# Unit-matrix matmuls in TensorE's waits while the first narrow attention layer fills its pipeline

## The chip, the cores and the metric

The kernel runs on one core of a Trainium2 chip. The metric is the device time of one execution in microseconds (us). Instructions run on five engines, each with its own queue: TensorE (PE; its weight loads are shown as PEld), VectorE (DVE), ScalarE (ACT), GpSimd (POOL) and SyncE (SP), which issues the DMAs. The engines meet only through semaphores. TensorE's clock has two levels, 1.2 and 2.4 GHz; the profile calls them a granted clock of 0.50 and 1.00.

## The reference

32 batches of 128 tokens with 128 features pass through four layers, all in float32: L0 (layer norm, wide self-attention, wide cross-attention, gated feed-forward), L1 (the narrow text attention that the change touches, then a feed-forward), L2 (wide cross-attention) and L3 (narrow cross-attention). The touched part is the attention of L1, with 16 heads of 8 features:

```python
q = (x @ Wq + bq).reshape(B, Tx, HEADS, HEAD_DIM).transpose(0, 2, 1, 3)
k = (xf @ Wk + bk).reshape(B, Txf, HEADS, HEAD_DIM).transpose(0, 2, 1, 3)
v = (xf @ Wv + bv).reshape(B, Txf, HEADS, HEAD_DIM).transpose(0, 2, 1, 3)
scores = jnp.einsum('bhqd,bhkd->bhqk', q * SCALE, k)
probs = jax.nn.softmax(scores, axis=-1)
attn = jnp.einsum('bhqk,bhkd->bhqd', probs, v)
out = attn.transpose(0, 2, 1, 3).reshape(B, Tx, D)
out = out @ Wo + bo
```

## The kernel before

The layers run one after the other as stages: L0's two attentions, its feed-forward, `text_attention` (L1), L1's feed-forward, and L2 and L3 together. Each stage writes out by hand what every engine does, in order, and ends with a barrier of all engines. The rows x, the turned context, the unit matrix `ident` and L1's weights lie on chip when `text_attention` begins.

`text_attention` is a pipeline over steps t from -5 to 34, one batch per step, written out without a loop. Its parts work on different batches in one step. TensorE's order in a step is: scores for the row maxima of batch t+2 (`scores_for_max`, L1014), interleaved with scores less the maxima of batch t (`scores_less_max`, L1026); the transposed maxima (`turn_maxima`, L1047); the weighted values of batch t-1 (`weigh`, L1058); the rest of both scores; the transpose of the rows of batch t+5 (`turn`, L1069); the end of earlier batches (`turn_back_and_out`, L1080 and L1085); and the projections to q and k of batch t+4 and to v of batch t+1 (`project`, L1091, L1092, L1095). A part is left out where its batch does not exist, so at steps below zero little stands between one wait and the next: steps -5 to -3 hold only `turn` and `project`, steps -2 and -1 also the scores of batches 0 and 1.

What TensorE waits for in these steps:

- `turn` and `project` share one PSUM bank, `a_bank`. Each waits until ScalarE has copied out what the other left there (`a_empty`; L1131 copies the turned rows to `hoT`, L1146 copies q and k to `qk`).
- `scores_for_max` of batch b waits for GpSimd (`parts_ready`), which spreads q and k of the batch into `q_part` and `k_apart`: four instructions on L1231, then two on L1234.
- There are three score banks for the four groups of heads, so the fourth group waits for VectorE's first maximum (`max_ready`, L1175).

`keep_clock(nc, to, ident, count)` (L131) issues `count` matmuls of the unit matrix by itself into a place in PSUM that nobody reads before it is written again. Each stage calls it once with ten at its start, ahead of its other TensorE work.

Of the kernel before, what the change touches and what calls it, by code (L numbers as in the profile page):

```python
# [126 lines left out]
def keep_clock(nc, to, ident, count):  # L127


    for _ in range(count):  # L130
        nc.tensor.matmul(to, ident[:, :], ident[:, :], start=True, stop=True)  # L131
# [802 lines left out]
def text_attention(nc, N, x, dst, ctxT, ident, quad_mask, waits):  # L934
# [12 lines left out]
    def real(b):  # L947
        return 0 <= b < BATCHES
# [8 lines left out]
    with ExitStack() as ctx:  # L957
# [20 lines left out]
        t_banks = ctx.enter_context(nc.psum_tensor(f"{N.name}_t_banks", [TOKENS, T_BANKS, GROUP, TOKENS], FP32))  # L978
# [13 lines left out]
        def s_bank(b, g):  # L992
            return s_banks[:, (4 * b + g) % S_BANKS, :, :]

        def t_nth(b, g):
            return 4 * b + T_ORDER.index(g)

        def t_bank(b, g):
            return t_banks[:, t_nth(b, g) % T_BANKS, :, :]

        @block.tensor
        def _(pe):
            keep_clock(nc, s_banks[:, 0, 0, :], ident, START_COUNT)
            for semaphore, value in waits:
                pe.wait_ge(semaphore, value)

            def scores_for_max(b, g, h):
                part = slice(QUAD * g, QUAD * (g + 1))
                if h == 0:
                    if g == 0:  # L1010
                        pe.wait_ge(parts_ready, b + 1)
                    if 4 * b + g >= S_BANKS:
                        pe.wait_ge(max_ready, 4 * b + g + 1 - S_BANKS)
                last = nc.tensor.matmul(s_bank(b, g)[:, 2 * (1 - h):2 * (1 - h) + 2, :],  # L1014
                                        q_part[part, b % 4, h, :], k_apart[part, b % 4, 2 * h:2 * h + 2, :],
                                        start=True, stop=True, tile_position=(QUAD * g, 0))
                if h == 1:
                    last.then_inc(s_full, 1)

            def scores_less_max(b, g, j):  # L1020
                part = slice(QUAD * g, QUAD * (g + 1))
                if j == 0:
                    pe.wait_ge(b_empty, nth_b["mT", b - 1])
                    if t_nth(b, g) >= T_BANKS:
                        pe.wait_ge(exp_ready, t_nth(b, g) + 1 - T_BANKS)
                last = nc.tensor.matmul(t_bank(b, g)[:, j, :], k_apart[part, b % 4, j, :],  # L1026
                                        q_part[part, b % 4, j // 2, :],
                                        start=True, stop=True, tile_position=(QUAD * g, 0))
                if j == GROUP - 1:
                    last.then_inc(t_full, 1)  # L1030

            def both_scores(t, s_groups, t_groups):
                for h in range(2):
                    if real(t + 2):
                        for g in s_groups:
                            scores_for_max(t + 2, g, h)
                    if real(t):
                        for j in (2 * h, 2 * h + 1):
                            for g in t_groups:
                                scores_less_max(t, g, j)  # L1040

            def turn_maxima(t):
                b = t + 1
                pe.wait_ge(max_ready, 4 * b + 4)
                if nth_b["mT", t] > 1:
                    pe.wait_ge(b_empty, nth_b["mT", t] - 1)
                nc.tensor.transpose(b_bank[:, 0, :], maxima[:, b % 2, :, :, :].rearrange("p g j d -> p (g j d)"),  # L1047
                                    ident[:, :]).then_inc(b_full, 1)

            def weigh(t):  # L1050
                b = t - 1
                pe.wait_ge(exp_ready, 4 * b + 4)
                pe.wait_ge(a_empty, nth_a["PV", t] - 1)
                for half in range(2):
                    for e in range(2):
                        for c in range(4):
                            pair = 4 * half + c
                            last = nc.tensor.matmul(a_bank[QUAD * c:QUAD * (c + 1), half, :],  # L1058
                                                    v[:, b % 2, pair, :, :].rearrange("p e k -> p (e k)")
                                                    [:, QUAD * e:QUAD * (e + 1)],  # L1060
                                                    exps[:, b % 2, 2 * pair + e, :],
                                                    start=e == 0, stop=e == 1, tile_position=(0, QUAD * c))
                last.then_inc(a_full, 1)

            def turn(t):
                if nth_a["turn", t] > 1:
                    pe.wait_ge(a_empty, nth_a["turn", t] - 1)
                if real(t + 5):
                    last = nc.tensor.transpose(a_bank[:, 0, :], x[:, t + 5, :], ident[:, :])  # L1069
                if real(t - 2):  # L1070
                    pe.wait_ge(b_empty, nth_b["D", t - 1])
                    last = nc.tensor.transpose(a_bank[:, 1, :], rows_o[:, :, :].rearrange("p h d -> p (h d)"),
                                               ident[:, :])
                last.then_inc(a_full, 1)

            def turn_back_and_out(t):
                pe.wait_ge(b_empty, nth_b["D", t] - 1)
                if real(t - 3):
                    pe.wait_ge(a_empty, nth_a["turn", t - 1])
                    last = nc.tensor.matmul(b_bank[:, 2, :], hoT[:, (t - 1) % 2, 1, :], N.wo[:, :],  # L1080
                                            start=True, stop=True)
                if real(t - 1):
                    pe.wait_ge(a_empty, nth_a["PV", t])
                    for half in range(2):
                        last = nc.tensor.transpose(b_bank[:, half, :], weighed[:, half, :], ident[:, :])  # L1085
                last.then_inc(b_full, 1)

            def project(t):
                pe.wait_ge(a_empty, nth_a["qkv", t] - 1)
                if real(t + 4):  # L1090
                    nc.tensor.matmul(a_bank[:, 0, :], N.wq[:, :], hoT[:, (t - 1) % 2, 0, :], start=True, stop=True)  # L1091
                    last = nc.tensor.matmul(a_bank[:, 1, :], N.wk[0:N.kv_rows, :], ctxT[0:N.kv_rows, t + 4, :],  # L1092
                                            start=True, stop=True)
                if real(t + 1):
                    last = nc.tensor.matmul(a_bank[:, 2, :], ctxT[0:N.kv_rows, t + 1, :], N.wv[0:N.kv_rows, :],  # L1095
                                            start=True, stop=True)
                last.then_inc(a_full, 1)

            for t in STEPS:
                both_scores(t, (0, 1), (2, 3))  # L1100
                if ("mT", t) in nth_b:
                    turn_maxima(t)
                if ("PV", t) in nth_a:
                    weigh(t)
                both_scores(t, (2, 3), (0, 1))
                if ("turn", t) in nth_a:
                    turn(t)
                if ("D", t) in nth_b:
                    turn_back_and_out(t)
                if ("qkv", t) in nth_a:  # L1110
                    project(t)
# [1328 lines left out]
```

## Time and profile before

| what | value |
|---|---|
| three runs: median, lowest, highest | 1678.29, 1677.02, 1679.84 us |
| profiled execution, its own time | 1682.89 us |
| span of the profile, first to last instruction | 1681.2 us |
| mean granted clock of TensorE | 0.982 |
| busy share of PE, DVE, ACT, POOL | 97%, 74%, 70%, 42% |

1.7 us of the profiled execution lie around its span. In the page's forty slices of 42 us the granted clock is shown as 9 (0.9 or more) in all but two; the slice that holds the start of `text_attention` shows 7, and a later one 8. A matmul in float32 stands in the profile as two records, so ten matmuls are counted as x20. Starts are in us from the beginning of the span.

### The profile page before, as it was taken

Reading aid. Unit: us, or ns where it says so; the run is one execution under the profiler, and the core shown is the slowest. Engines: PE = TensorE matmul, PEld = TensorE weight load, DVE = VectorE, ACT = ScalarE, POOL = GpSimd, SP = SyncE. Lnnn points to the kernel's source line nnn. Section 1 sums busy time; section 2 is a strip of 40 time slices with the busy share of each in tenths; the row PEclk is TensorE's granted clock in tenths of the full one; section 3 lists DMA queues with packets and bytes.
Section 4 is the critical chain, followed back from the end, with each engine's and each line's share of the span. In section 5 each row is a group of like instructions: output and inputs, shape, how many; then the busy total and the mean of one; then the engine's idle time right before and its main releaser. Section 6 shows DMA issues by size and latency. Waiting matters only on the chain. (4 is left out here: it accounts for less than half of the span.)

```text
span 1681.2 us, 47955 instructions
## 1 busy us (share of the span) xinstructions
PE 1627.3 (97%) x16432; PEld 1351.8 (80%) x16432; DVE 1248.1 (74%) x2406; ACT 1176.6 (70%) x3648; POOL 712.9 (42%) x1045
## 2 busy tenths in 40 slices
PE   7999999999999999989989998988999999999997
PEld 6888888888888888879868887877888888888876
DVE  5777777777777777757647775655888888888884
ACT  4777777777777777753336665445888888888886
POOL 3444444454444444423244442633343434343440
PEclk9999999999999999999979999998999999999999
DMA  6777667788667776740000000014444444444440
GB/s 186 200 198 186 185 184 195 208 209 217 188 186 182 200 185 186 188 125 1 0 2 3 3 3 2 0 52 126 121 140 125 134 128 131 131 128 133 126 131 8
DMA packets 225245, 211.60 MB, mean 126 GB/s; under 512 B 19474, under 2 KB 222804, under 8 KB 225108
## 3 DMA queue, kind: packets, MB, share of 16 engines
q1 hardware_dynamic: 225108, 209.92, 45.3%
q8 instruction: 67, 1.10, 0.3%
q14 instruction: 70, 0.57, 0.1%
HBM read 109.72 MB, written 100.14 MB: 125 GB/s over the span
## 5 line engine op out<-in xcount | busy, mean ns | idle before, releaser
L907 POOL TENSOR_TENSOR L_probs<-L_probs,L_inv_sum 128x1024 f32<-128x1024 f32 x128 | 242.8, 1897 | 87.6 <-DVE L_inv_sum L803 87.6
L691 ACT ACTIVATE L_probs<-L_scores,L_neg_max 128x128 f32<-128x128 f32 x512 | 183.2, 387 | 133.9 <-DVE L_neg_max L783 133.9
L777 DVE TENSOR_REDUCE L_row_max<-L_scores 128x8 f32<-128x1024 f32 x128 | 156.1, 1220 | 41.6 <-PE L_scores L549 41.6
L2104 POOL TENSOR_TENSOR L2L_w_probs<-L2L_w_probs,L2L_w_inv_sum 128x1024 f32<-128x1024 f32 x64 | 121.4, 1897 | 125.0 <-DVE L2L_w_inv_sum L1907 124.8
L809 DVE STREAM_TRANSPOSE L_squares<-L_probs 128x1024 f32<-128x1024 f32 x125 | 152.9, 1224 | 0.3 <-POOL L_probs L907 0.3
L549 PE MATMUL L_scores<-L_kT,L_qT 64*128 64x128 f32 x2048 | 131.8, 278 | 0.9 <-ACT L_kT L680 0.9
L1175 DVE TENSOR_REDUCE L_maxima<-L_s_banks 128x4 f32<-128x512 f32 x128 | 87.7, 687 | 57.5 <-PE L_s_banks L1014 57.4
L600 PE MATMUL L_ring<-L_probsT,L_v 128*64 128x128 f32 x2048 | 126.6, 276 | 3.2 <-issue 1.3
L549 PEld LDWEIGHTS L_scores<-L_kT,L_qT 64*128 64x128 f32 x2048 | 119.4, 188 | 12.5 <-ACT L_oT L680 8.1
L600 PEld LDWEIGHTS L_ring<-L_probsT,L_v 128*64 128x64 f32 x2048 | 110.5, 137 | 23.2 <-issue 19.1
L793 DVE TENSOR_REDUCE L_sums<-L_probs 128x8 f32<-128x1024 f32 x64 | 78.1, 1220 | 65.2 <-ACT L_probs L698 65.2
L1671 ACT ACTIVATE L2L_w_probs<-L2L_scores,L2L_w_neg_max 128x128 f32<-128x128 f32 x256 | 90.7, 372 | 43.3 <-DVE L2L_w_neg_max L1871 43.3
L691 ACT ACTIVATION_READ_ACCUMULATOR L_probs<-L_scores,L_neg_max 128x1 f32 x512 | 115.7, 226 | 0.0
L680 ACT ACTIVATE L_oT<-L_ring 128x512 f32<-128x512 f32 x128 | 76.6, 600 | 39.3 <-PE L_ring L600 39.3
L1860 DVE TENSOR_REDUCE L2L_w_row_max<-L2L_scores 128x8 f32<-128x1024 f32 x64 | 76.7, 1198 | 28.9 <-PE L2L_scores L1426 28.9
L1682 ACT ACTIVATE L2L_n_probs<-L2L_scores,L2L_n_neg_max 128x128 f32<-128x128 f32 x256 | 90.9, 378 | 5.1 <-DVE L2L_n_neg_max L1877 4.7
L1231 POOL TENSOR_SCALAR L_k_apart<-L_qk,quad_mask 128x128 f32<-128x128 f32 x128 | 55.7, 451 | 88.9 <-ACT L_qk L1146 88.9
L680 ACT ACTIVATE L_kT<-L_ring 128x512 f32<-128x512 f32 x128 | 76.8, 600 | 19.0 <-PE L_ring L557 19.0
L2080 POOL TENSOR_TENSOR L2L_n_x_bias<-L2L_n_rows_h,bias_L 128x128 f32<-128x128 f32 x32 | 14.6, 456 | 177.8 <-DVE x L1956 177.6
L680 ACT ACTIVATE L_qT<-L_ring 128x512 f32<-128x512 f32 x128 | 76.3, 596 | 16.2 <-PE L_ring L557 11.2
L1119 ACT ACTIVATE L_exps<-L_t_banks 128x512 f32<-128x512 f32 x128 | 69.4, 596 | 20.6 <-PE L_t_banks L1026 20.6
L1660 ACT ACTIVATE L2L_n_probsT<-L2L_ring 128x512 f32<-128x512 f32 x128 | 70.5, 613 | 17.5 <-PE L2L_ring L1453 17.4
(232 smaller groups left out, 4587.1 us busy)
## 6 DMA issues: line engine op xcount, KB each, us to landing
L_relay<-L_squares SPq DMA_DIRECT2D x125, 512.0 KB, 3.4
L_probsT<-L_relay SPq DMA_DIRECT2D x500, 128.0 KB, 3.6
L2L_relay<-L2L_w_squares SPq DMA_DIRECT2D x62, 512.0 KB, 3.2
L2L_w_probsT<-L2L_relay SPq DMA_DIRECT2D x248, 128.0 KB, 2.9
out_x<-x SPq DMA_DIRECT2D x32, 64.0 KB, 2.7
L0a_wq<-in_L_xattn_Wq SPq DMA_DIRECT2D x2, 256.0 KB, 3.0
L0a_wk<-in_L_xattn_Wk SPq DMA_DIRECT2D x2, 256.0 KB, 3.7
L0a_wv<-in_L_xattn_Wv SPq DMA_DIRECT2D x1, 512.0 KB, 6.4
```

The source lines that it names most:

```text
L549: last = nc.tensor.matmul(scores[:, s, r, i, :], q[part, i, at.n % 2, :], k[part, i, at.n % 2, :], start=True, stop=True, tile_position=(h ...
L600: last = nc.tensor.matmul(to[WIDE * r:WIDE * (r + 1), TOKENS * i:TOKENS * (i + 1)], v[:, at.n % 2, WIDE * h:WIDE * (h + 1)], probsT[:, at. ...
L680: nc.scalar.activation(to, src, ACT.Copy).then_inc(emptied["act"], 1)
L691: done = nc.scalar.activation(slot_probs(at, 0)[:, n, :], scores[:, 0, r, i, :], ACT.Exp, scale=layer_of(at).scale, bias=neg_max[:, n:n + ...
L777: nc.vector.tensor_reduce(row_max[:, s, :], slot(s), AX.X, ALU.max).then_inc(max_ready[s], 1)
L793: nc.vector.tensor_reduce(sums[:, :, 1, :], slot_probs(at, 1).rearrange("p (r i) k -> p r i k", r=2), AX.X, ALU.add).then_inc(sum_ready, 1)
L809: nc.vector.transpose(squares[:, at.n % 2, :, SLOT_HEADS * s:SLOT_HEADS * (s + 1), :] .rearrange("p j h a -> p h j a"), slot_probs(at, s). ...
L907: nc.gpsimd.tensor_tensor(to, to, inv_sum[:, :, s, :].unsqueeze(3) .to_broadcast([TOKENS, 2, GROUP, TOKENS]), ALU.mult).then_inc(divided, 1)
L1175: nc.vector.tensor_reduce(maxima[:, b % 2, g, :, 0:1].rearrange("p j d -> p (j d)"), s_bank(b, g), AX.X, ALU.max, negate=True).then_inc(ma ...
L1671: done = nc.scalar.activation(w_slot(at, 0)[:, h, :], scores[:, 0, r, i, :], ACT.Exp, scale=W.scale, bias=w_neg_max[:, h:h + 1], accum_out ...
L1682: done = nc.scalar.activation(n_slot(at, 0)[:, h, :], scores[:, 0, r, i, :], ACT.Exp, scale=N.scale, bias=n_neg_max[:, h:h + 1], accum_out ...
L2104: nc.gpsimd.tensor_tensor(to, to, w_inv_sum[:, :, s, :].unsqueeze(3) .to_broadcast([TOKENS, 2, GROUP, TOKENS]), ALU.mult).then_inc(w_divid ...
```

## The change

Three calls of `keep_clock` are added inside TensorE's program of `text_attention`: three unit-matrix matmuls ahead of the wait for `parts_ready` of batches 0 and 1; two ahead of `turn` and two ahead of `project` at every step below zero. They go to the last of the three banks `t_banks`, whose first real use is at step 0, later in TensorE's own order. `turn` runs at steps -5 to -1 and `project` at steps -4 to -1, so 2 x 5 + 2 x 4 + 3 x 2 = 24 matmuls of 128x128 are added. No other engine's program, and no wait, changes.

```diff
@@ -1008,6 +1008,8 @@
                 if h == 0:
                     if g == 0:
+                        if b < 2:
+                            keep_clock(nc, t_banks[:, T_BANKS - 1, 0, :], ident, 3)
                         pe.wait_ge(parts_ready, b + 1)
@@ -1063,6 +1065,8 @@
             def turn(t):
+                if t < 0:
+                    keep_clock(nc, t_banks[:, T_BANKS - 1, 0, :], ident, 2)
                 if nth_a["turn", t] > 1:
                     pe.wait_ge(a_empty, nth_a["turn", t] - 1)
@@ -1086,6 +1090,8 @@
             def project(t):
+                if t < 0:
+                    keep_clock(nc, t_banks[:, T_BANKS - 1, 0, :], ident, 2)
                 pe.wait_ge(a_empty, nth_a["qkv", t] - 1)
```

TensorE's order at the start of the stage before, from the ten opening matmuls (L131) to the second projection to q and k; `L_a_bank` is the shared bank:

```order
L131 MATMUL L_s_banks<-ident 128x128 x10
L1069 MATMUL L_a_bank<-ident,x 128x128 x2
L1091 MATMUL L_a_bank<-L_hoT,L_wq 128x128
L1092 MATMUL L_a_bank<-ctxT,L_wk 128x128
L1069 MATMUL L_a_bank<-ident,x 128x128
L1091 MATMUL L_a_bank<-L_hoT,L_wq 128x128
L1092 MATMUL L_a_bank<-ctxT,L_wk 128x128
```

The same place of TensorE's order now, where the rest of the file has moved down by some lines (L1069 is now L1073, L1091 is L1097, L1092 is L1098):

```order
L131 MATMUL L_s_banks<-ident 128x128 x10
L131 MATMUL L_t_banks<-ident 128x128 x2
L1073 MATMUL L_a_bank<-ident,x 128x128
L131 MATMUL L_t_banks<-ident 128x128 x2
L1073 MATMUL L_a_bank<-ident,x 128x128
L131 MATMUL L_t_banks<-ident 128x128 x2
L1097 MATMUL L_a_bank<-L_hoT,L_wq 128x128
L1098 MATMUL L_a_bank<-ctxT,L_wk 128x128
L131 MATMUL L_t_banks<-ident 128x128 x2
L1073 MATMUL L_a_bank<-ident,x 128x128
L131 MATMUL L_t_banks<-ident 128x128 x2
```

A pair of unit-matrix matmuls now stands ahead of each transpose of rows and of each pair of projections; the first pair stands directly behind the opening ten.

TensorE's order before around the scores of batches 0 and 1 (steps -2 and -1; L1014 writes `s_banks`, L1047 transposes the maxima of batch 0):

```order
L1091 MATMUL L_a_bank<-L_hoT,L_wq 128x128
L1092 MATMUL L_a_bank<-ctxT,L_wk 128x128
L1014 MATMUL L_s_banks<-L_k_apart,L_q_part 128x256 x8
L1069 MATMUL L_a_bank<-ident,x 128x128
L1091 MATMUL L_a_bank<-L_hoT,L_wq 128x128
L1092 MATMUL L_a_bank<-ctxT,L_wk 128x128
L1014 MATMUL L_s_banks<-L_k_apart,L_q_part 128x256 x4
```

The same place of TensorE's order now (L1014 is L1016):

```order
L1097 MATMUL L_a_bank<-L_hoT,L_wq 128x128
L1098 MATMUL L_a_bank<-ctxT,L_wk 128x128
L131 MATMUL L_t_banks<-ident 128x128 x3
L1016 MATMUL L_s_banks<-L_k_apart,L_q_part 128x256 x8
L131 MATMUL L_t_banks<-ident 128x128 x2
L1073 MATMUL L_a_bank<-ident,x 128x128
L131 MATMUL L_t_banks<-ident 128x128 x2
L1097 MATMUL L_a_bank<-L_hoT,L_wq 128x128
L1098 MATMUL L_a_bank<-ctxT,L_wk 128x128
L131 MATMUL L_t_banks<-ident 128x128 x3
L1016 MATMUL L_s_banks<-L_k_apart,L_q_part 128x256 x4
```

Three matmuls now precede the first scores of each of the two batches; the real instructions keep their order.

## Rows read from the trace of the kernel before

**Rows 1.** Busy time by stretch; each engine's us, then PEclk, the granted clock.
```profile
841.50:844.50 3.00, 1.65 (x9) 0.83 (x7) 0.00 (x0) 1.05 (x4) 0.33 (x1) 1.00 0.00 0
844.00:845.00 1.00, 0.61 (x2) 0.42 (x3) 0.00 (x0) 0.28 (x1) 0.83 (x2) 0.91 0.00 0
845.00:846.00 1.00, 0.87 (x4) 0.58 (x3) 0.00 (x0) 0.09 (x1) 1.00 (x4) 0.50 0.06 16
850.00:860.00 10.00, 9.27 (x32) 5.75 (x31) 4.71 (x9) 0.94 (x3) 2.60 (x6) 0.50 0.00 0
865.00:866.00 1.00, 0.96 (x16) 0.65 (x9) 0.53 (x1) 0.00 (x1) 0.00 (x0) 0.85 0.00 0
880.00:890.00 10.00, 9.94 (x178) 8.29 (x182) 6.88 (x17) 6.41 (x16) 4.70 (x11) 1.00 0.01 3
1104.00:1107.00 3.00, 1.50 (x12) 1.14 (x11) 1.45 (x7) 0.00 (x0) 1.73 (x5) 1.00 0.00 0
...
1029.00:1032.00 3.00, 1.66 (x10) 1.26 (x10) 0.89 (x4) 0.68 (x3) 0.00 (x0) 1.00 0.00 0
```

**Rows 2.** TensorE in order of time: start, length, instructions [idle before, releaser].
```profile
3.62 4.61 PE L131 MATMUL L_scores<-ident 128*128 128x128 f32 x20 [3.62 <-PEq L207]
...
839.20 2.47 PE L131 MATMUL L_s_banks<-ident 128*128 128x128 f32 x20 [0.78 <-PEq L2184]
841.50 0.27 PE L1069 MATMUL L_a_bank<-ident,x 128*128 128x128 f32 x1
842.14 0.33 PE L1069 MATMUL L_a_bank<-ident,x 128*128 128x128 f32 x1 [0.37 <-ACT L_hoT L1131]
842.84 0.49 PE L1091 MATMUL L_a_bank<-L_hoT,L_wq 128*128 128x128 f32 x2 [0.37 <-ACT L_hoT L1131]
...
844.02 0.33 PE L1069 MATMUL L_a_bank<-ident,x 128*128 128x128 f32 x1 [0.47 <-ACT L_qk L1146]
844.72 0.73 PE L1091 MATMUL L_a_bank<-L_hoT,L_wq 128*128 128x128 f32 x2 [0.37 <-ACT L_hoT L1131]
...
846.82 2.08 PE L1014 MATMUL L_s_banks<-L_k_apart,L_q_part 32*128 32x256 f32 x10 [0.95 <-POOL L_q_part L1234]
849.68 2.07 PE L1014 MATMUL L_s_banks<-L_k_apart,L_q_part 32*128 32x256 f32 x6 [0.78 <-DVE L_maxima L1175]
851.68 0.47 PE L1069 MATMUL L_a_bank<-ident,x 128*128 128x128 f32 x1
852.52 0.79 PE L1091 MATMUL L_a_bank<-L_hoT,L_wq 128*128 128x128 f32 x2 [0.37 <-ACT L_hoT L1131]
...
853.67 2.08 PE L1014 MATMUL L_s_banks<-L_k_apart,L_q_part 32*128 32x256 f32 x8
...
860.94 0.80 PE L1014 MATMUL L_s_banks<-L_k_apart,L_q_part 32*128 32x256 f32 x2
```

**Rows 3.** The other engines in the same steps, in order of time.
```profile
844.17 1.74 POOL L1231 TENSOR_SCALAR L_k_apart<-L_qk,quad_mask 128x128 f32<-128x128 f32 x4 [4.37 <-ACT L_qk L1146]
...
848.93 1.29 DVE L1175 TENSOR_REDUCE L_maxima<-L_s_banks 128x4 f32<-128x512 f32 x2 [7.59 <-PE L_s_banks L1014]
...
863.17 1.09 ACT L1119 ACTIVATE L_exps<-L_t_banks 128x512 f32<-128x512 f32 x2 [1.57 <-PE L_t_banks L1026]
```

**Rows 4.** TensorE in order of time, step 0's projections and step 1.
```profile
866.33 0.49 PE L1091 MATMUL L_a_bank<-L_hoT,L_wq 128*128 128x128 f32 x2 [0.37 <-ACT L_hoT L1131]
...
867.19 0.48 PE L1014 MATMUL L_s_banks<-L_k_apart,L_q_part 32*128 32x256 f32 x2
...
868.30 0.33 PE L1047 MATMUL L_b_bank<-ident,L_maxima 128*128 128x128 f32 x1
868.56 1.08 PE L1058 MATMUL L_a_bank<-L_exps,L_v 128*32 128x128 f32 x32
869.57 0.48 PE L1014 MATMUL L_s_banks<-L_k_apart,L_q_part 32*128 32x256 f32 x2
...
870.67 0.33 PE L1069 MATMUL L_a_bank<-ident,x 128*128 128x128 f32 x1
```

## The prediction

> **What bounds the kernel now.** I first read the page's table of engines and its slices: TensorE is busy for 97% of the span, at full clock nearly everywhere, and one of the two slices where it is not holds the start of the touched stage. The chain of waits, followed back from the end, does not reach that stage, so I read the stage by itself: busy time by stretches, then TensorE's own rows in order of time, then those of the engines it waits for. The stretches show a filled pipeline in which TensorE is busy 9.94 of 10 us at 2.4 GHz [rows 1]. So once the pipeline runs, every microsecond by which it starts earlier ends the stage earlier, and since stages end at a barrier, the kernel too. The filling is different. TensorE was busy for 1.65 us of the 3 us from 841.5, and then the granted clock fell: the stretch 844 to 845 has 0.91, which is 0.82 us at 1.00 and the rest at 0.50, so the fall lies at 844.82. The stretch 865 to 866 has 0.85, so it rose at 865.30 [rows 1]. For 20.5 us between them TensorE ran at 1.2 GHz, and from 850 to 860 it was busy 9.27 of 10 us: in this stretch the slow TensorE is the bound.
>
> **What the change adds.** 24 unit-matrix matmuls. At 2.4 GHz ten of them hold the queue from 839.20 until the next row at 841.50, so 0.23 us each; at the program's start the same ten took 4.61 us, so I take 0.46 us each for the lower clock [rows 2]. All 24 are 5.5 us at the high and 11.0 us at the low price. Nothing is removed. Each group stands ahead of a wait, so it is hidden as far as that wait lasts, and delays everything behind it in TensorE's queue by the rest.
>
> Place by place, at 2.4 GHz [rows 2]:
> - Ahead of the first `turn` there is no wait: the transpose at 841.50 follows the opening ten. Two matmuls, 0.46 us, are exposed.
> - The second `turn` starts 0.64 us after the first, held by ScalarE's copy. A transpose takes the queue for as long as any 128x128 matmul, 0.23 us; with two more that is 0.69. Exposed: 0.05.
> - `project` starts 0.70 us after `turn` (842.14 to 842.84, held by ScalarE); 0.69 us now fills it. Exposed: 0.
> - `turn` after `project` is held for 1.18 us (842.84 to 844.02); two projections and two unit matmuls are 0.92. Exposed: 0. So this much of the chain moves by 0.51 us in all.
> - The scores of batch 0 wait for GpSimd: `project` at 844.72, scores at 846.82, 2.10 us apart, of which two projections and three unit matmuls take 1.15. Hidden. GpSimd's work begins when ScalarE's copy of q and k is done, 844.17 [rows 3], and moves by the same 0.51: scores of batch 0 at 847.33.
>
> If that holds the clock up, the steps behind it run at 2.4 GHz, and their new lengths are:
> - Step -2. The first maximum began 2.11 us after the scores did (846.82 to 848.93) [rows 2, 3]; two passes of scores one after the other are about 1.7 us of it at 1.2 GHz, which halve, so 1.25. One maximum is 0.65 (1.29 for two) [rows 3], and 0.10 later the held scores go on (848.93 + 0.65 to 849.68) [rows 2, 3]: 2.0 us. From there to `turn` were 2.00 us (849.68 to 851.68), halved 1.0. Then two unit matmuls in front of `turn`, where nothing waits: 0.46. To `project` 0.70 as above, its two projections 0.58 (half of 852.52 to 853.67), three unit matmuls ahead of the scores of batch 1, whose parts GpSimd has long made: 0.69. Sum 5.43, where before 846.82 to 853.67 was 6.85. Step -1 begins at 852.76.
> - Step -1. Again 2.0 and 1.0 for the scores around the maximum, 0.46 exposed, 0.70 to `project`, and 0.86 for its three projections at full clock (866.33 to 867.19) [rows 2, 4]. Sum 5.02, before 7.27 (853.67 to 860.94). Step 0 begins at 857.78.
> - Step 0 has no added matmuls. From step 1, which ran at 2.4 GHz [rows 4]: scores 1.11 (867.19 to 868.30), transposed maxima 0.26, second scores 1.10 (869.57 to 870.67), then 0.70 and 0.86: 4.03. I add 0.45 because the second scores must wait for ScalarE's first exponential (0.55 each, 1.09 for two [rows 3]), which can begin only when the first scores have ended. Sum 4.5, before 6.25 (860.94 to 867.19). Step 1 begins at 862.3 instead of 867.19.
>
> That is 4.9 us earlier. Exposed in it are 0.51 + 0.46 + 0.69 + 0.46 = 2.1 us of unit matmuls; the other 3.4 us lie in waits. Behind it nothing changes: the pipeline is bound by TensorE at full clock. The profiled execution would take 1682.89 - 4.9 = 1678.0. It is 4.6 us above the median of the runs; I take the gain as the same there, since the clock fell because of the stage's own waits: 1678.29 - 4.9 = 1673.4 us.
>
> Bounds, with the clock held. The most: no wait for a maximum in step -1 (0.5) and none for the exponential in step 0 (0.45), which is 5.9. The least: none of the unit matmuls hidden, 3.4 us more on the path, which leaves 1.5. I stay near the upper end because the waits that hide them are rows of their own.
>
> **What is not shown.** No row says how much work keeps the clock up, only examples. From 1104 to 1107 TensorE was busy 1.50 of 3 us and the clock stayed at 1.00; from 1029 to 1032 it was busy 1.66 and the clock fell soon after, as it did here with 1.65 [rows 1]. So a half-idle stretch may go either way. With the change, 841.4 to 846.4 has almost no hole: gaps of at most 0.3 us. One hole is left. Unit matmuls and projections end about 846.4, and the scores of batch 0 start at 847.33: 0.95 us of waiting for GpSimd, followed by scores that use 32 of 128 rows and wait 0.78 us once more for a maximum [rows 2]. This is the place where I expect the clock to fall if it falls.
>
> The Trainium skill has a rule that speaks against this change there: its page "TensorE: Matmul & The Clock Gate", section "A second HAM failure mode: psum-queue depth-cycling", says that short idles between groups of matmuls, if frequent enough, make the clock swing between its levels. The fall at 844.82 after holes of 0.37 to 0.47 us agrees with it [rows 1, 2]; by it the remaining holes could cost the clock as well, which would be the first rival's time in place of 1673.4.
>
> **The rivals.**
> - The clock falls in the remaining hole and rises after about one step. For it: the hole is larger than any before the fall (0.95 against 0.47 us) [rows 2]. Against it: the work ahead of the hole is now dense, and afterwards the matmuls are dense enough to bring the clock back sooner than before. Price: step -1 at 1.2 GHz is its old 7.27 plus 0.92 ahead of `turn` and 0.55 ahead of `project` (0.84 us of gap, 851.68 to 852.52, against 3 x 0.46), 8.7 instead of 5.0. Of the gain 1.2 remains: 1677.1 us.
> - Slower: the unit matmuls do not keep the clock, it falls near 844.8 as before, and from there they run at 0.46 us in a TensorE-bound stretch. 0.51 us were lost ahead of the fall, then 0.92 and 0.55 at step -2, 1.38 ahead of the scores of batch 1, 0.92 and 0.55 at step -1: 4.8 us late, 1683.1. It decides as soon as the low clock lasts for both steps -2 and -1. Against it: the clock was up behind the opening ten, which are the same matmuls, and fell only 3.3 us after them [rows 1, 2].
> - The clock stays up, but little of the added work is hidden or another engine is late next (GpSimd's parts, VectorE's maxima), the lower bound above: 1676.8 us.
>
> **How the numbers follow.** About 0.2%, 3.4 us, is what a measurement of this kernel tells from no change. I give the forecast 0.62 (its own range 1672.0 to 1675.5), the first rival 0.20, the slower one 0.07, the last 0.11. Faster by more than 3.4 us: nearly all of the forecast (0.60), a quarter of the first rival, where the clock comes back within the step (0.05): 0.65. Slower: the slower rival and a little of the first, if the low clock lasts longer than a step: 0.08. Within: 0.27. The range goes from 1671.0, beyond the upper bound of the gain (1672.4) by the scatter of the runs, to 1678.8, which takes in the first and the last rival.
>
> **What would show it.** In the profile after: granted clock 1.00 from 844 to 865 in the place of 0.50; unit-matrix rows of some 0.23 us each between the transposes; the first `turn` 0.46 later than the end of the opening ten; scores of batch 0 still released by GpSimd; steps -2, -1 and 0 of 5.4, 5.0 and 4.5 us; the mean granted clock up by about 20.5 x 0.5 / 1681 = 0.006, from 0.982 to 0.988. The prediction is wrong if the clock falls behind the scores of batch 0, if a group sits on the path where I hid it, or if step 1 begins earlier but the filled pipeline does not.

## The result and the profile after

The changed kernel is faster: 1674.94 us median of 12 runs (1668.30 to 1679.38) against 1680.11 us for the kernel before in the same 12 rounds (1675.54 to 1687.56). The ratio is 0.9962 with a 95% interval of 0.9949 to 0.9975; on 1680 us this is a gain of 6.4 us, with 4.2 and 8.6 as its ends. The two medians differ by 5.2 us. Forecast were a gain of 4.9 us and a median of 1673.4 us, reckoned from 1678.29, the median of the three runs of the kernel before that were known then.

The profiled execution took 1670.54 us (span 1668.8), 12.4 us less than the one before. Of that, 4.8 us are this stage's, as the rows below show. I therefore use one measure throughout, the *filling*: from the start of the stage's opening ten matmuls to the first scores of step 1. Before, it was 839.20 to 867.19, 27.99 us [rows 2, 4].

TensorE in order of time in the kernel after, with the columns of [rows 2] (L1073 is the old L1069, L1016 the old L1014, L1097 the old L1091):

```profile
840.20 2.47 PE L131 MATMUL L_s_banks<-ident 128*128 128x128 f32 x20 [0.78 <-PEq L2190]
842.50 0.61 PE L131 MATMUL L_t_banks<-ident 128*128 128x128 f32 x4
842.95 0.27 PE L1073 MATMUL L_a_bank<-ident,x 128*128 128x128 f32 x1
843.06 0.61 PE L131 MATMUL L_t_banks<-ident 128*128 128x128 f32 x4
843.59 0.33 PE L1073 MATMUL L_a_bank<-ident,x 128*128 128x128 f32 x1
843.75 0.61 PE L131 MATMUL L_t_banks<-ident 128*128 128x128 f32 x4
844.28 0.49 PE L1097 MATMUL L_a_bank<-L_hoT,L_wq 128*128 128x128 f32 x2
...
846.72 0.83 PE L131 MATMUL L_t_banks<-ident 128*128 128x128 f32 x6
848.26 1.13 PE L1016 MATMUL L_s_banks<-L_k_apart,L_q_part 32*128 32x256 f32 x10 [0.71 <-POOL L_q_part L1240]
850.17 1.13 PE L1016 MATMUL L_s_banks<-L_k_apart,L_q_part 32*128 32x256 f32 x6 [0.78 <-DVE L_maxima L1181]
851.23 0.71 PE L131 MATMUL L_t_banks<-ident 128*128 128x128 f32 x4
...
853.73 1.13 PE L1016 MATMUL L_s_banks<-L_k_apart,L_q_part 32*128 32x256 f32 x8
...
858.75 0.48 PE L1016 MATMUL L_s_banks<-L_k_apart,L_q_part 32*128 32x256 f32 x2
...
863.39 0.48 PE L1016 MATMUL L_s_banks<-L_k_apart,L_q_part 32*128 32x256 f32 x2
```

The reader is to see four things. Between the transposes and the projections, where [rows 2] had holes of 0.37 and 0.47 us, unit-matrix rows now stand and the bracket with the wait is gone. The hole ahead of batch 0's scores is still there, 0.71 us, released by GpSimd, and behind it the wait for the maximum, 0.78. Scores that took 2.08 us take 1.13. And step 1 begins 23.19 us after the opening ten did, 4.80 us sooner than before.

Busy time by stretch after, with the columns of [rows 1]:

```profile
845.00:846.00 1.00, 0.97 (x9) 0.78 (x8) 0.00 (x0) 0.54 (x2) 0.39 (x1) 1.00 0.00 0
850.00:860.00 10.00, 9.83 (x82) 7.67 (x82) 5.10 (x11) 1.49 (x5) 3.87 (x10) 1.00 0.00 0
```

The granted clock is 1.00 where [rows 1] has 0.50. The ten microseconds from 850 hold 82 matmul records instead of 32; 22 of the 82 are added unit-matrix records, and the pipeline is further on.

**Where the other 7.6 us of this profile came from.** The next stages' opening tens, before and then after:

```profile
1032.84 1.41 PE L131 MATMUL L1ff_gate<-ident 128*128 128x128 f32 x5 [0.65 <-PEq L957]
1101.94 2.25 PE L131 MATMUL L2L_scores<-ident 128*128 128x128 f32 x18 [0.79 <-PEq L2184]
```

```profile
1029.03 2.47 PE L131 MATMUL L1ff_gate<-ident 128*128 128x128 f32 x20 [0.65 <-PEq L957]
1097.12 2.47 PE L131 MATMUL L2L_scores<-ident 128*128 128x128 f32 x20 [0.79 <-PEq L2190]
```

(Some records of these matmuls are missing in the trace before; the waits ahead of the rows are the same, so their starts can be compared.) L1's attention took 193.64 us before (839.20 to 1032.84) and 188.83 after: the 4.8 us of the filling and nothing else. The stage itself began 1.0 us later in the profile after. L1's feed-forward took 69.10 and 68.09, and the rest up to the end of the span 579.3 and 571.7 (1681.2 - 1101.94 and 1668.8 - 1097.12). What can be seen to differ there is the clock; that it accounts for all of the 7.6 us is not shown. The same two stretches before and then after:

```profile
1020.00:1040.00 20.00, 15.63 (x186) 13.11 (x175) 6.65 (x33) 8.01 (x20) 1.88 (x5) 0.91 0.01 2
1100.00:1180.00 80.00, 69.19 (x572) 56.13 (x571) 48.76 (x92) 46.73 (x149) 29.19 (x42) 0.87 0.30 93
```

```profile
1020.00:1040.00 20.00, 15.33 (x158) 12.78 (x158) 8.50 (x38) 8.68 (x20) 5.41 (x13) 1.00 0.00 1
1100.00:1180.00 80.00, 67.36 (x657) 56.11 (x659) 54.60 (x100) 52.30 (x175) 31.66 (x47) 0.98 0.37 113
```

The mean clock from 1100 to 1180 was 0.87 in the one execution and 0.98 in the other, in code that the change does not touch.

### The profile page after: what moved, and what is told of

It reads as the page before. It is cut to its first block and busy times, and to the rows that moved or that the text cites. A ratio compares the mean times of both kernels' runs of the same rounds, so it can differ in the third digit from the quotient of the medians.

```text
span 1668.8 us, 48051 instructions
## 1 busy us (share of the span) xinstructions
PE 1613.7 (97%) x16480; PEld 1343.5 (81%) x16480; DVE 1247.8 (75%) x2406; ACT 1174.2 (70%) x3648; POOL 712.2 (43%) x1045
```

## The experiments

My theory: the unit matrices keep the clock at 2.4 GHz through the filling, and the stage's real work then runs at the speed of the filled pipeline. Rivals: the first profile's gain was chance; the clock is still lost at the holes that are left; or it is lost anyway and the added work only costs. This is the filling in every profile, with the starts of the opening ten and of step 1's first scores:

| kernel | from | to | filling | granted clock in it |
|---|---|---|---|---|
| before | 839.20 | 867.19 | 27.99 | 0.50 from 845 to 865 |
| before_again | 841.81 | 869.11 | 27.30 | 0.50 from 851 to 867 |
| after | 840.20 | 863.39 | 23.19 | 1.00 |
| after_again | 837.96 | 861.17 | 23.21 | 1.00 |
| after_third | 838.91 | 864.95 | 26.04 | lost twice between 850 and 861 |
| hidden_only | 839.25 | 865.82 | 26.57 | 0.50 from 849 to 862.5 |
| hidden_again | 842.24 | 863.34 | 21.10 | 1.00 |
| holes_filled | 839.19 | 860.97 | 21.78 | 1.00 |
| holes_again | 839.27 | 861.06 | 21.79 | 1.00 |
| early_only | 840.50 | 868.03 | 27.53 | 0.50 from 852 to 872.5 |
| late_only | 840.94 | 867.72 | 26.78 | 0.50 from 850 to 856, once more after it |
| all_ahead | 838.47 | 872.93 | 34.46 | 0.50 from 851 to 875 |
| by_transpose | 842.27 | 870.85 | 28.58 | 0.50 from 852 to 869 |
| transposes_doubled | 838.62 | 861.69 | 23.07 | 1.00 |

In early_only and all_ahead the low clock outlasts the filling, so the measure understates what they lost.

**The changed kernel again (after_again), no edit.**

> The changed kernel once more, unaltered. Measure of the filling: from the opening ten matmuls of the narrow stage to the first scores of step 1, which took 28.0 us before and 23.2 us in the changed kernel's first profile. Theory (the added matmuls keep the clock at 2.4 GHz through the filling, whatever else varies from run to run): 23.2 us again, granted clock 1.00 from 841 to 865. The other 7.6 us by which the first profile was shorter lie in other stages and are chance: the span differs from that profile's 1668.8 us, the timed gain lies near 5 us. Rival (the whole 12.4 us belong to the change): span near 1669 us again.

Measured: filling 23.21 us, span 1670.5 us; ratio 0.9963 (0.9950 to 0.9976). The filling repeats to 0.02 us, 4.78 us less than in the first profile before. The span is 1.7 us longer than the first one, so part of that one's 12.4 us was chance, but not as much as I expected: the timed gain is again 6.2 us, not 5.

**Only the matmuls that lay in waits (hidden_only).**

```diff
-                        if b < 2:
+                        if b == 0:
                             keep_clock(nc, t_banks[:, T_BANKS - 1, 0, :], ident, 3)
             def turn(t):
-                if t < 0:
+                if t in (-4, -3):
```

> 15 of the 24 added matmuls: only those that lay in waits (turn at steps -4 and -3, project at steps -4 to -1, the three ahead of batch 0's scores). Left out: two ahead of the first turn, two each ahead of turn at -2 and -1, three ahead of batch 1's scores. Theory (the clock holds by what fills the waits; the nine only lengthen the path): filling 0.46+0.46+0.69+0.46 = 2.1 us shorter than 23.2, so 21.1 us, and 2 us faster than the changed kernel. Rival (the nine are needed as well, since the hole ahead of batch 0's scores is behind them in order and the rest is too thin): the clock falls somewhere between 848 and 858, filling 23 to 27 us.

Measured: ratio 0.9959 (0.9945 to 0.9972), filling 26.57 us: in the profiled execution the clock fell. TensorE around the fall, then the granted clock:

```profile
846.88 1.13 PE L1016 MATMUL L_s_banks<-L_k_apart,L_q_part 32*128 32x256 f32 x10 [0.73 <-POOL L_q_part L1240]
848.79 2.00 PE L1016 MATMUL L_s_banks<-L_k_apart,L_q_part 32*128 32x256 f32 x6 [0.78 <-DVE L_maxima L1181]
```

```profile
848.00:849.00 1.00, 0.22 (x4) 0.21 (x4) 0.95 (x2) 0.00 (x0) 1.00 (x4) 0.94 0.00 0
849.00:850.00 1.00, 1.00 (x5) 0.82 (x6) 0.34 (x2) 0.00 (x0) 0.42 (x1) 0.50 0.00 0
```

It fell directly behind the two holes of 0.73 and 0.78 us, at the place that the prediction's first rival named, though in the kernel that has fewer matmuls than the one it was written for. The rival's number came out; whether the nine missing matmuls or the holes were to blame was left to the next runs.

**The same kernel again (hidden_again), no edit.**

> The version with 15 hidden matmuls again. In its first profile the clock fell at 848.9 and the filling took 26.6 us, yet its timed gain was as large as the changed kernel's. Theory (its holes are large enough to lose the clock in some executions and not in others): filling 21 us without a fall, or about 26 with one; either is in line, but 21 would settle it. Rival (it loses the clock always, and its timed gain comes from another stage): a fall near 849 again.

Measured: filling 21.10 us, just the forecast of the theory, without a fall. The same instructions with the same two holes:

```profile
849.88 1.13 PE L1016 MATMUL L_s_banks<-L_k_apart,L_q_part 32*128 32x256 f32 x10 [0.73 <-POOL L_q_part L1240]
851.78 1.12 PE L1016 MATMUL L_s_banks<-L_k_apart,L_q_part 32*128 32x256 f32 x6 [0.78 <-DVE L_maxima L1181]
```

The second row is 1.12 us long instead of 2.00. So with these two holes the clock was lost in one execution and kept in the other, and the nine matmuls are 2.09 us of pure path when it holds (23.19 - 21.10; forecast 2.1).

**The changed kernel a third time (after_third), no edit.**

> The changed kernel a third time, as partner of the next run on the same chip. Theory: clock 1.00 through the filling, 23.2 us, timed gain near 6 us. Rival (two profiles held by chance): a fall behind batch 0's scores, filling over 25 us.

Measured: ratio 0.9962 (0.9945 to 0.9979), filling 26.04 us. The rival came: this time the full change lost the clock too, and regained it and lost it again:

```profile
838.00:850.00 12.00, 9.70 (x76) 8.08 (x74) 3.78 (x7) 3.08 (x7) 5.70 (x15) 1.00 0.00 1
850.00:851.00 1.00, 1.00 (x7) 1.00 (x7) 0.92 (x2) 0.00 (x0) 0.00 (x0) 0.67 0.00 0
851.00:853.00 2.00, 2.00 (x12) 2.00 (x11) 0.00 (x0) 0.50 (x2) 0.00 (x0) 0.50 0.00 0
853.00:854.00 1.00, 1.00 (x7) 0.84 (x8) 0.00 (x0) 0.16 (x1) 0.74 (x2) 0.62 0.00 0
857.00:858.00 1.00, 1.00 (x6) 1.00 (x7) 1.00 (x2) 0.00 (x0) 0.00 (x0) 0.58 0.00 0
```

The fall at 850 comes while TensorE is busy without a break; the holes lie just before it, as in hidden_only. The low clock lasted 6.8 us here, in two pieces, against 13.7 us in hidden_only, which lacks the matmuls ahead of `turn` in steps -2 and -1 and ahead of batch 1's scores; that these made the difference is likely, from one execution each. It is the first rival's course, but not its price: against the profiles that held, the loss cost 2.85 us (26.04 - 23.19), where the rival had 3.7 (8.7 - 5.0).

**The holes filled too (holes_filled, holes_again).** To the 15 hidden matmuls come three more ahead of batch 0's scores and five ahead of the waits for a maximum:

```diff
-                        if b < 2:
-                            keep_clock(nc, t_banks[:, T_BANKS - 1, 0, :], ident, 3)
+                        if b == 0:
+                            keep_clock(nc, t_banks[:, T_BANKS - 1, 0, :], ident, 6)
                         pe.wait_ge(parts_ready, b + 1)
+                    if g == 3 and b < 2:
+                        keep_clock(nc, t_banks[:, T_BANKS - 1, 0, :], ident, 3 - b)
             def turn(t):
-                if t < 0:
+                if t in (-4, -3):
```

> The 15 hidden matmuls of the run before, with three more ahead of batch 0's scores (six in all), three ahead of the fourth score group of batch 0 and two ahead of that of batch 1, where TensorE waits for VectorE's first maximum; 23 in all, none where TensorE does not wait. Theory (in the run with 15 the clock fell because of the holes left around batch 0's scores, 0.7 and 0.8 us, and not because nine matmuls were missing elsewhere): clock 1.00 through the filling, filling 21.1 us, 7 us faster than before and 2 us faster than the changed kernel. Rival (what carried the clock in the changed kernel are the nine ahead of steps -2 and -1's own work): the clock falls again between 848 and 852, filling near 26.6 us.

> The version with 23 unit-matrix matmuls in waits alone, again, beside the changed kernel. Theory (its filling of 21.8 us against 23.2 is there in every run): filling 21.8 us, 1.4 us faster than the changed kernel in the filling, in the timed ratios a difference of about 0.1%, at the edge of what these rounds tell. Rival (the first run's 0.51% was luck in other stages): ratio as the changed kernel's.

Measured: ratios 0.9949 (0.9932 to 0.9965) and 0.9948 (0.9930 to 0.9965), fillings 21.78 and 21.79 us, clock 1.00 in both. TensorE at the two former holes in the first of them:

```profile
845.25 1.50 PE L131 MATMUL L_t_banks<-ident 128*128 128x128 f32 x12
846.80 1.13 PE L1018 MATMUL L_s_banks<-L_k_apart,L_q_part 32*128 32x256 f32 x10
847.87 0.94 PE L131 MATMUL L_t_banks<-ident 128*128 128x128 f32 x6
848.73 1.13 PE L1018 MATMUL L_s_banks<-L_k_apart,L_q_part 32*128 32x256 f32 x6
```

No bracket is left: the waits are over when the unit matrices are. The filling is 0.7 us above the forecast of 21.1: step -1, 851.12 to 856.33, takes 5.21 us where hidden_again's takes 4.53 (854.18 to 858.71). The two matmuls ahead of batch 1's maximum were not hidden; why they cost 0.68 us and not their own 0.45 stays open. That the holes were what lost the clock is likely from where it fell, but two held fillings do not prove it: of the five profiles with these holes (three of the changed kernel, two with the 15), three held as well. The two executions here are also alike far beyond this stage (span 1666.8 us and mean clock 0.993 in both), so the second adds little, and over its 18 timed executions the mean clock lies between 0.987 and 0.996, no higher than the changed kernel's 0.987 to 0.997. In the rounds that timed both, its median was 1672.01 us against 1676.01 for the changed kernel. Its intervals overlap the changed kernel's, so that it is better than the change rests on the fillings more than on the times.

**Only the first 13 (early_only).**

```diff
-                        if b < 2:
+                        if b == 0:
             def turn(t):
-                if t < 0:
+                if t < -2:
             def project(t):
-                if t < 0:
+                if t < -2:
```

> Only the 13 matmuls up to batch 0's scores (turn and project at steps -5 to -3, three ahead of batch 0's scores); steps -2 and -1 as before. Theory (the fall at 844.8 was due to the first three steps alone, and steps -2 and -1 can hold the clock by their own work): clock 1.00 throughout, filling 23.2 less 0.46+0.69+0.46 = 21.6 us. Rival (steps -2 and -1 need their own): the clock falls after 848; those steps then take up to 6.9 and 7.3 us as before, filling up to 27.5 us.

Measured: 27.53 us; the rival. The clock held through the first three steps and most of step -2 (which took 4.81 us), then it was lost for the rest of the filling:

```profile
852.00:853.00 1.00, 0.76 (x3) 0.76 (x4) 0.53 (x1) 0.19 (x1) 0.00 (x0) 0.53 0.00 0
860.00:870.00 10.00, 9.63 (x84) 8.04 (x83) 3.09 (x6) 3.44 (x9) 3.83 (x9) 0.50 0.01 2
```

Since kernels with added work in steps -2 and -1 lost the clock there too, this one execution does not prove that steps -2 and -1 lose it by themselves. In it, as in the two profiles of the kernel before, the clock once lost stayed low for 17 to 20.5 us.

**Only the last 11 (late_only).**

```diff
-                        if b < 2:
+                        if b == 1:
             def turn(t):
-                if t < 0:
+                if -3 < t < 0:
             def project(t):
-                if t < 0:
+                if -3 < t < 0:
```

> Only the 11 matmuls of steps -2 and -1 (turn and project there, three ahead of batch 1's scores); nothing up to batch 0's scores. The price of the added matmuls at the low clock. Theory (the clock falls near 845 as before, and the 11 stand at 0.46 us each in a TensorE-bound stretch): 0.92+0.55+1.38+0.92+0.55 = 4.3 us on top of 28.0, filling 32.3 us, less if the denser work raises the clock sooner. Rival (they bring the clock back within step -2): filling below 27 us.

Measured: 26.78 us; the rival, which had set 27 as its bound. The added rows at the low clock, and what followed:

```profile
852.58 1.22 PE L131 MATMUL L_t_banks<-ident 128*128 128x128 f32 x4
...
855.51 1.21 PE L131 MATMUL L_t_banks<-ident 128*128 128x128 f32 x6
856.65 1.13 PE L1016 MATMUL L_s_banks<-L_k_apart,L_q_part 32*128 32x256 f32 x8
```

Step -2 took 8.08 us (848.57 to 856.65). The like case is before_again, where the clock fell at nearly the same place: 6.17 us (849.43 to 855.60). So the added matmuls, which ran at half speed, cost 1.9 us there. But the clock came back at the step's end, and the scores at 856.65 took 1.13 us again; it was lost once more from 859.7 to 863.1. With all that the filling was shorter than either profile of the kernel before (27.99 and 27.30), so in this execution the work done at the low clock was paid back.

**All 24 ahead of the first turn (all_ahead).**

```diff
-            keep_clock(nc, s_banks[:, 0, 0, :], ident, START_COUNT)
+            keep_clock(nc, s_banks[:, 0, 0, :], ident, START_COUNT + 24)
```

and the three calls of the change taken out.

> The same 24 matmuls, all directly behind the opening ten and none in the waits. Theory (what counts is that they stand in the waits): 24 x 0.23 = 5.5 us exposed ahead of the first turn, then the clock falls during the first thin steps as in the kernel before; filling 28.0 + 5.5 = 33.5 us. Rival (a longer dense start is enough to carry the clock over the thin steps): clock 1.00, filling 21.1 + 5.5 = 26.6 us.

Measured: 34.46 us, and 1687.90 us in one run. The theory, at 33.5: the matmuls cost their 5.4 us (7.66 us from the opening call to the first `turn` instead of 2.30), and the clock was lost as without them, at 851:

```profile
838.47 7.83 PE L131 MATMUL L_s_banks<-ident 128*128 128x128 f32 x68 [0.78 <-PEq L2184]
846.13 0.27 PE L1069 MATMUL L_a_bank<-ident,x 128*128 128x128 f32 x1
```

```profile
851.00:852.00 1.00, 0.55 (x3) 0.52 (x6) 0.00 (x0) 0.00 (x0) 1.00 (x3) 0.57 0.00 0
```

In this one execution the same work in one place ahead of the waits only cost. The other 1.1 us of the 34.46 lie in step 0, which took 7.36 us instead of 6.25 (865.57 to 872.93), because the clock stayed low beyond it.

**Transposes in place of matmuls (by_transpose, transposes_doubled).** The same places, in the second kernel with twice the counts:

```diff
-        nc.tensor.matmul(to, ident[:, :], ident[:, :], start=True, stop=True)
+        nc.tensor.transpose(to, ident[:, :], ident[:, :])
```

> The 24 places of the change, with a transpose of the unit matrix in place of the unit matrix multiplied by itself. Theory from the Trainium skill (page TensorE: Matmul & The Clock Gate, section Part 4: PE-mode transpose: a transpose does not count as TensorE work for the clock): the clock falls near 845 as in the kernel before, filling 28 to 33 us. Rival (it counts like any matmul of this shape): clock 1.00, filling 23.2 us.

> 48 transposes of the unit matrix in the 24 places, two for each unit-matrix matmul, since a transpose turned out to hold TensorE for 0.11 us where a matmul holds it for 0.23. Theory from the Trainium skill (a transpose does not count as TensorE work for the clock): the clock falls between 845 and 852, filling over 27 us. Rival (the earlier run with transposes lost the clock only because half the work stood in the waits): clock 1.00, filling 23.2 us.

Measured: 28.58 us with 24, and 23.07 us with 48. The first run tells nothing about the rule, because it was not a like exchange: a pair of transposes holds TensorE 0.21 us, a pair of matmuls 0.45:

```profile
844.58 0.38 PE L129 MATMUL L_t_banks<-ident 128*128 128x128 f32 x2
844.79 0.27 PE L1078 MATMUL L_a_bank<-ident,x 128*128 128x128 f32 x1
```

With 48 the time in the waits is that of the change:

```profile
840.92 0.60 PE L129 MATMUL L_t_banks<-ident 128*128 128x128 f32 x4
841.36 0.27 PE L1078 MATMUL L_a_bank<-ident,x 128*128 128x128 f32 x1
```

```profile
844.00:865.00 21.00, 19.11 (x219) 14.71 (x219) 10.39 (x20) 6.52 (x17) 12.99 (x30) 1.00 0.00 1
```

and the clock held from 844 to 865. The Trainium skill's page "TensorE: Matmul & The Clock Gate", section "Part 4: PE-mode transpose", has it that the higher clock does not engage for transposes, which do not count as busy in the same way. With float32 transposes of the unit matrix this execution goes against that: the clock held at 1.00 for 21 us, and where page and measurement differ the measurement decides. It is one execution, beside a clock that was sometimes kept and sometimes lost with matmuls too, so it shows no more than that.

**The kernel before again (before_again), no edit.**

> The kernel before once more, unaltered, for a second profile. Theory (the fall during the first thin steps belongs to the stage, the other falls are chance): the clock falls between 842 and 849 again and the filling is 27 to 29 us, while the other short stretches at 1.2 GHz lie elsewhere than in the first profile. Rival (the fall in this stage is chance too): no fall there, filling near 20 us.

Measured: 27.30 us, a fall in the filling again. But it came at 850, 8.3 us after the opening ten began instead of 5.6, so not "between 842 and 849" as I wrote:

```profile
850.00:851.00 1.00, 0.84 (x7) 0.16 (x2) 0.14 (x1) 0.00 (x0) 1.00 (x3) 0.58 0.00 0
867.00:868.00 1.00, 0.88 (x13) 0.57 (x8) 0.60 (x1) 0.08 (x1) 0.00 (x0) 0.89 0.00 0
```

So the filling lost the clock in both profiles of the kernel before, at different moments.

## Why the prediction was right, and where it was not

- *The stage is read by itself, its filling is bound by a slow TensorE.* Right. L1's attention gained 4.81 us in the first profile, all of it in the filling.
- *The sum of 4.9 us.* In two of three profiles of the changed kernel the filling gained 4.80 and 4.78 us. Step by step: shift of batch 0's scores 0.44 (8.06 us after the opening ten instead of 7.62; forecast 0.51); step -2 5.47 (forecast 5.43); step -1 5.02 (forecast 5.02); step 0 4.64 (forecast 4.5, because the wait for the exponential, put at 0.45, was 0.62: the second scores took 1.72 us, 860.11 to 861.83, against 1.10).
- *What a transpose holds.* Wrong: the prediction gave it the 0.23 us of a matmul. The rows after have 0.11 (842.95 to 843.06): a transpose is one record, a matmul two. So the second `turn`, which starts 0.64 us behind the first as before, was fully hidden, and the 0.05 us charged to it were none. I could have read that from [rows 2], where the transposes are x1.
- *The clock holds.* Right in two profiles of three; in the third the first rival came, at the place it was given, behind the holes around batch 0's scores. I had set the two at 0.62 and 0.20. The rival was priced too high, 3.7 us for 2.85: it took a whole step -1 at 1.2 GHz, and the clock was low for parts of steps -2 and -1 instead (6.91 and 6.21 us for 5.47 and 5.02). Over all fourteen profiles: of the eight with matmuls, or twice as many transposes, in the waits of every step below zero, six held the clock through the filling; of the six with part of that work or none there, not one did.
- *The slower rival.* Its term was oversized. It charged the added matmuls at the low clock with 4.8 us and let the low clock last through steps -2 and -1. Step -2's share of that was 2.85 us; late_only has 1.9 there, against before_again, and the clock back at the step's end.
- *The mean clock of the profile.* Forecast 0.988, measured 0.997, then 0.995 and 0.992: the prediction took the clock of all other stages as it was. It is not fixed there. From 1100 to 1180 it was 0.87 and 0.98 in the first two profiles, and 0.87 again in hidden_again, whose filling held.
- *The median.* 1674.94 us lies in the range. The gain in the filling, as the mean of three profiles against the first one before, is less than the timed gain: (4.80 + 4.78 + 1.95) / 3 = 3.8 us against 6.2 to 6.4 by the ratios (5.2 to 6.0 between the medians); against the second one before (27.30) it is 0.7 less still. The interval of the first timing begins at 4.2. So the median came out well in part for a reason that the prediction did not have. The clocks of all executions on record point to it: the median of their mean granted clocks is 0.984 for the kernel before (53 executions) and 0.992 for the changed kernel (33). Over 1680 us that difference is an estimated 27 us less at the low clock (0.008 x 1680 / 0.5), more than the 20.5 us that the filling had at most in its two profiles. So the other stages, too, spent less time at the low clock, and that is not the chance of a few profiles. Why, for instance because they start at another moment, stays open; no experiment here changed that alone.

## What to carry to other kernels

When a pipeline fills, read its first steps apart from the rest: an engine whose clock depends on its work may be slowest just where it has least to do. Work that only keeps an engine busy belongs ahead of waits, in a measure that the wait covers (a pair holds 0.45 us, and 0.64 less the transpose's 0.11 were free); put where nothing waits, it is path, 2.1 us of the 5.5 here, and put all in one place it only cost. Look at the largest hole first: with the small ones filled and two of 0.7 and 0.8 us left, the clock was still lost in some executions. And do not judge such a change by one profile: the same kernel kept the clock in one execution and lost it in the next. Last, compare a stage by its own rows, since between profiles of one and the same kernel another stage can move as much as the change does: from the opening ten of L2 and L3 to the end of the span, the two profiles of the kernel before differ by 4.8 us (579.3 and 574.5).

## What was not expected of the hardware

- The same instructions with the same waits kept the clock in one execution and lost it in another: fillings of 21.10 and 26.57 us in one kernel, 23.21 and 26.04 in another. The Trainium skill's page "TensorE: Matmul & The Clock Gate", section "What's actually happening", says that the moment at which the clock rises after a kernel's start varies from run to run of the same kernel. These pairs show more than that: a later fall came in one execution and did not come in the other.
- The clock fell in after_third in the midst of dense work, 1.5 us after the second hole, and in hidden_only just after dense work had begun again, 0.1 us after it. What runs at the moment of the fall is here not what was thin; the rows just ahead of it are.
- A transpose of the unit matrix holds TensorE for half the time of a float32 matmul of the same shape, 0.11 against 0.23 us, and in one execution 48 of them held the clock as 24 matmuls did.
